# Three of nine batch norm parts moved from VectorE to GpSimd in a graph network kernel

**Trace summary.** One profiled execution on the slowest core, in us unless ns is written; L12 is line 12 of the kernel. 1 busy time (PEld: TensorE's weight loads), 2 busy tenths in 40 slices (PEclk: granted clock), 3 DMA queues, 4 the chain that ended last, 5 costly groups with the idle time before them and its releaser, 6 DMA issues. The chain is left out here.

```text
span 11474.5 us, 161498 instructions
## 1 busy us (share of the span) xinstructions
PE 7290.0 (64%) x48982; PEld 6257.5 (55%) x48982; DVE 5182.5 (45%) x11575; ACT 1319.1 (11%) x2967; POOL 8045.4 (70%) x8453
## 2 busy tenths in 40 slices
PE   3566666665666666411115886666666699799798
PEld 2444444444444444311114885655565589789788
DVE  6535555543455555666763333344444322322322
ACT  3301111110000000111110001111111100100100
POOL 0377777767777777577777775777777677577576
PEclk9878888886777777655557997777777799899899
DMA  7746666666666666200005994444444599799799
GB/s 285 277 131 200 199 197 197 196 194 233 205 227 229 231 233 233 77 1 1 1 1 188 338 338 149 119 121 122 121 122 122 165 337 344 282 335 345 280 347 325
DMA packets 907602, 2308.99 MB, mean 201 GB/s; under 512 B 297965, under 2 KB 508558, under 8 KB 781726
## 3 DMA queue, kind: packets, MB, share of 16 engines
q1 hardware_dynamic: 422654, 1463.61, 34.3%
q0 software_dynamic: 323520, 661.43, 19.7%
q10 hardware_dynamic: 160992, 178.25, 5.0%
HBM read 1727.66 MB, written 574.88 MB: 201 GB/s over the span
## 5 line engine op out<-in xcount | busy, mean ns | idle before, releaser
L897 POOL DMA_INDIRECT BIG<-t_cell,IDX x3330 | 3155.4, 948 | 1526.5 <-issue 1515.2
L1086 PE MATMUL PS<-BIG,OH 128*128 128x273 f32 (+3 forms) x12330 | 3058.9, 406 | 997.9 <-DVE BIG L1918 962.8
L1086 PEld LDWEIGHTS PS<-BIG,OH 128*128 128x128 f32 (+1 forms) x12330 | 2386.3, 224 | 1542.2 <-issue 1146.5
L1172 PE MATMUL PS<-BIG 128*128 128x192 bf16 x25480 | 2317.4, 249 | 264.4 <-DMA BIG<-counts 257.7
L1172 PEld LDWEIGHTS PS<-BIG 128*128 128x128 bf16 x25480 | 2196.2, 99 | 334.5 <-issue 325.2
L897 POOL DMA_INDIRECT BIG<-t_mp,IDX x1755 | 1665.6, 949 | 716.5 <-issue 707.4
L897 POOL DMA_INDIRECT BIG<-t_p,IDX x1665 | 1593.4, 957 | 571.8 <-issue 570.6
L1918 DVE TENSOR_TENSOR BIG<-BIG,PS 128x1280 f32<-128x1280 f32 x666 | 988.9, 1485 | 1486.5 <-DMA BIG<-t_cell,IDX 1486.3
L875 POOL DMA_INDIRECT counts<-BIG x1110 | 1074.8, 968 | 404.0 <-issue 337.7
L1895 DVE TENSOR_TENSOR OH<-REL,PS 128x640 f32<-128x640 f32 (+1 forms) x1467 | 1183.8, 813 | 137.1 <-PE PS L1086 61.5
L1120 PE MATMUL PS<-BIG 128*128 128x128 f32 x3330 | 636.8, 358 | 782.2 <-DVE BIG L1925 773.0
(11 more groups left out here) (222 smaller groups left out, 5169.7 us busy)
## 6 DMA issues: line engine op xcount, KB each, us to landing
BIG<-counts SPq DMA_DIRECT2D x780, 1056.0 KB
t_cell<-BIG SPq DMA_DIRECT2D x196, 1280.0 KB, 5.3
counts<-BIG SPq DMA_DIRECT2D x37, 5568.0 KB, 22.4
BIG<-in_dst_row ACTq DMA_DIRECT2D x333, 240.0 KB
BIG<-t_cell,IDX POOLq DMA_INDIRECT x3330
BIG<-t_mp,IDX POOLq DMA_INDIRECT x1755
BIG<-in_ef ACTq DMA_DIRECT2D x333, 80.0 KB
BIG<-t_p,IDX POOLq DMA_INDIRECT x1665
```

What stands on the lines that cost most here:

```text
L897: nc.gpsimd.indirect_dma_start(to[:, j, :], None, table, bass.IndirectOffsetOnAxis(ap=IDX[:, at, column:column + 1], axis=0)).then_inc(gat ...
L1086: last = nc.tensor.matmul(WIN[:, 0:out_w], hot[:, j * P:(j + 1) * P], src[:, j, :], start=False, stop=(c == CHUNKS - 1 and j == CT - 1))
L1172: last = nc.tensor.matmul(DWIN[win], CB[r][:, m * P:(m + 1) * P], HS[:, r * z.third + m, :], start=(r == 0 and m == 0), stop=(r == THIRDS ...
```

**Old kernel.**

| what | value |
|---|---|
| time, median of 3 | 11469.83 us (11467.54 to 11474.93) |
| the profiled execution | 11476.27 us, span 11474.5 us |
| busy share of the span | PE 64%, PEld 55%, DVE 45%, ACT 11%, POOL 70% |
| indirect gathers from t_mp, three passes (L897) | x1755, 1665.6 us, mean 949 ns |
| 9877 to 9907 us (first batch norm) | DVE busy 29.63 us, ACT 20.99 us, POOL 0.00 us, PE 4.56 us; DMA share 0.62, 220 GB/s |
| 9940 to 10300 us (pass 5) | PE busy 316.73 us, POOL 272.53 us in 288 gathers; DMA share 0.91, 321 GB/s |
| stores of parts of HS | x9, 528.0 KB each, median 4.3 us to landing |
| loads of thirds of the counts | 1056.0 KB each |

**Reference program.**

```python
def _mp_layer(x, src_f, dst_f, ea_f, W, b):
    m = jnp.concatenate([x[dst_f], x[src_f], ea_f], axis=1) @ W.T + b
    agg = jax.ops.segment_sum(m, dst_f, num_segments=n)
    return jax.nn.relu(agg)

def _batchnorm(x, gamma, beta, eps=1e-05):
    mu = x.mean(axis=0)
    var = x.var(axis=0)
    return (x - mu) * jax.lax.rsqrt(var + eps) * gamma + beta
...
h = _mp_layer(x, src_f, dst_f, ea_f, W0, b0)
h = jax.nn.relu(_batchnorm(h, g0, be0))
h = _mp_layer(h, src_f, dst_f, ea_f, W1, b1)
h = jax.nn.relu(_batchnorm(h, g1, be1))
h = _mp_layer(h, src_f, dst_f, ea_f, W2, b2)
```

**Patch.** GpSimd takes parts 2, 5 and 8 of each batch norm: multiply, add and a relu in place, then the rest and the third term, each operation waiting for the one before it (`Links`), 15 in all. VectorE keeps parts 0, 1, 3, 4, 6 and 7, with four operations each. ScalarE makes the first and second term of all nine parts in a fixed order; it leaves out its relu on `H` for GpSimd's parts. SyncE and TensorE wait for the parts on the semaphore of the engine that makes them. GpSimd begins when `bn_var` has been raised a second time, behind the last of the statistics. Left out below: three semaphores at the start of the kernel that are merged into others to make room.

```diff
--- before.py
+++ after.py
@@ -13,6 +13,10 @@
 PAIR = 2
 RING = PAIR * UNIT
 PARTS = 9
+POOL_PARTS = (2, 5, 8)
+POOL_OPS = 15
+POOL_SHIFTED, POOL_REST, POOL_THIRD = (3, 7, 12), (4, 9, 14), (8, 13, 15)
+VECTOR_PARTS = tuple(q for q in range(PARTS) if q not in POOL_PARTS)
 NB = 3
 ROWS_STEP = NB * P
 TAIL = 2
...
@@ -666,7 +668,10 @@
                     hold(sp)
                 if n in (5, 6):
                     for q in range(PARTS):
-                        sp.wait_ge(sem("normed"), PARTS * (n - 5) + q + 1)
+                        if q in POOL_PARTS:
+                            sp.wait_ge(sem("pool_part"), POOL_OPS * (n - 5) + POOL_THIRD[POOL_PARTS.index(q)])
+                        else:
+                            sp.wait_ge(sem("normed"), len(VECTOR_PARTS) * (n - 5) + VECTOR_PARTS.index(q) + 1)
                         hold(sp)
                         sp.dma_start(by_partition(t_mp[n - 4])[:, blocks_in(q), :],
                                      HS[:, blocks_in(q), :]).then_inc(sem("mp_stored"), 16)
@@ -948,8 +953,44 @@
                 pool.wait_ge(phase_done, n + 1)
                 slow_pass(n)
 
+            def norm_parts(l):
+
+                link = Links(pool, sem("pool_part"), l, POOL_OPS)
+                pool.wait_ge(sem("bn_var"), 2 * l + 2)
+                hold(pool)
+
+                def pool_shift(q):
+                    rows = H[:, blocks_in(q), :]
+                    some = [P, rows.shape[1], F]
+                    link(nc.gpsimd.tensor_tensor(rows, rows, STAT[:, 3, :].unsqueeze(1).to_broadcast(some), ALU.mult))
+                    link(nc.gpsimd.tensor_tensor(rows, rows, STAT[:, 2, :].unsqueeze(1).to_broadcast(some), ALU.add))
+                    link(nc.gpsimd.tensor_scalar(rows, rows, 0.0, None, ALU.max))
+
+                def pool_rest(q):
+                    pool.wait_ge(sem("pool_fed"), 2 * THIRDS * l + (1, 3, 5)[POOL_PARTS.index(q)])
+                    link(nc.gpsimd.tensor_tensor(REST[q], H[:, blocks_in(q), :], HS[:, blocks_in(q), 0:F], ALU.subtract))
+
+                def pool_third(q):
+                    some = HS[:, blocks_in(q), :]
+                    pool.wait_ge(sem("pool_fed"), 2 * THIRDS * l + (2, 4, 6)[POOL_PARTS.index(q)])
+                    link(nc.gpsimd.tensor_tensor(some[:, :, 2 * F:3 * F], REST[q], some[:, :, F:2 * F], ALU.subtract))
+
+                first, second, third = POOL_PARTS
+                pool_shift(first)
+                pool_rest(first)
+                pool_shift(second)
+                pool_third(first)
+                pool_rest(second)
+                pool_shift(third)
+                pool_third(second)
+                pool_rest(third)
+                pool_third(third)
+                link.end()
+
             for n in range(len(passes)):
                 per_route(pool, flag, lambda: sum_or_fast(n), lambda: slow_after(n))
+                if n in (4, 5):
+                    norm_parts(n - 4)
 
 
 
@@ -1163,7 +1204,8 @@
                         step, win, r = q // (NB * THIRDS), q // THIRDS % NB, q % THIRDS
                         pe.wait_ge(third_in[r], 16 * (z.thirds // THIRDS * i0 + q // THIRDS + 1))
                         if n > 4 and q < THIRDS:
-                            pe.wait_ge(sem("normed"), PARTS * (n - 5) + PARTS // THIRDS * (q + 1))
+                            pe.wait_ge(sem("normed"), len(VECTOR_PARTS) // THIRDS * (THIRDS * (n - 5) + q + 1))
+                            pe.wait_ge(sem("pool_part"), POOL_OPS * (n - 5) + POOL_THIRD[q])
                         if r == 0 and win in (0, 2) and not (i0 == 0 and step == 0):
                             pe.wait_ge(dense_free, 2 * z.dense_steps * i0 + 2 * step - (1 if win == 0 and step else 0))
                         hold(pe)
@@ -1513,19 +1555,51 @@
             for n in range(len(passes)):
                 per_route(act, flag, lambda: (sum_pass if n in sum_passes else fast_pass)(n), lambda: slow_pass(n))
                 if n in (4, 5):
-                    act.wait_ge(sem("bn_var"), n - 3)
+                    act.wait_ge(sem("bn_var"), 2 * (n - 4) + 1)
                     nc.scalar.activation(STAT[:, 3, :], STAT[:, 2, :], ACT.Sqrt).then_inc(sem("bn_rstd"), 1)
-                    for q in range(PARTS + 1):
-                        if q < PARTS:
-                            act.wait_ge(sem("shifted"), PARTS * (n - 4) + q + 1)
-                            nc.scalar.activation(HS[:, blocks_in(q), 0:F], H[:, blocks_in(q), :], ACT.Relu
-                                                 ).then_inc(sem("relued"), 1)
-                        if q > 0:
-                            rows = H[:, blocks_in(q - 1), :]
-                            act.wait_ge(sem("rest_ready"), PARTS * (n - 4) + q)
-                            nc.scalar.activation(HS[:, blocks_in(q - 1), F:2 * F], REST[q - 1], copy
-                                                 ).then_inc(sem("second_ready"), 1)
+                    full = len(VECTOR_PARTS) * (n - 4)
+
+                    def first_term(q):
+                        on_pool = q in POOL_PARTS
+                        if on_pool:
+                            act.wait_ge(sem("pool_part"), POOL_OPS * (n - 4) + POOL_SHIFTED[POOL_PARTS.index(q)])
+                        else:
+                            act.wait_ge(sem("shifted"), full + VECTOR_PARTS.index(q) + 1)
+                        nc.scalar.activation(HS[:, blocks_in(q), 0:F], H[:, blocks_in(q), :], ACT.Relu
+                                             ).then_inc(sem("pool_fed" if on_pool else "relued"), 1)
+
+                    def second_term(q):
+                        on_pool = q in POOL_PARTS
+                        if on_pool:
+                            act.wait_ge(sem("pool_part"), POOL_OPS * (n - 4) + POOL_REST[POOL_PARTS.index(q)])
+                        else:
+                            act.wait_ge(sem("rest_ready"), full + VECTOR_PARTS.index(q) + 1)
+                        nc.scalar.activation(HS[:, blocks_in(q), F:2 * F], REST[q], copy
+                                             ).then_inc(sem("pool_fed" if on_pool else "second_ready"), 1)
+                        if on_pool:
+                            act.sem_inc(sem("h_relued"), 1)
+                        else:
+                            rows = H[:, blocks_in(q), :]
                             nc.scalar.activation(rows, rows, ACT.Relu).then_inc(sem("h_relued"), 1)
+
+                    first_term(0)
+                    first_term(1)
+                    second_term(0)
+                    first_term(3)
+                    second_term(1)
+                    first_term(2)
+                    first_term(4)
+                    second_term(3)
+                    second_term(2)
+                    first_term(6)
+                    second_term(4)
+                    first_term(5)
+                    first_term(7)
+                    second_term(6)
+                    second_term(5)
+                    second_term(7)
+                    first_term(8)
+                    second_term(8)
 
 
 
...
@@ -2162,7 +2236,7 @@
                     continue
                 ph, l = f"n{n + 1}", n - 4
                 dve.wait_ge(sem("moments"), z.steps * (l + 1))
-                blink = Links(dve, sem("bn_link"), l, 8 + PARTS)
+                blink = Links(dve, sem("bn_link"), l, 9 + len(VECTOR_PARTS))
                 blink(v.tensor_scalar(STAT[:, 0, :], MOMENTS[:, 0:F], 1.0 / z.nodes, None, ALU.mult))
                 blink(v.tensor_scalar(STAT[:, 2, :], MOMENTS[:, F:2 * F], 1.0 / z.nodes, EPS, ALU.mult, ALU.add))
                 blink(v.tensor_tensor(STAT[:, 3, :], STAT[:, 0, :], STAT[:, 0, :], ALU.mult))
@@ -2173,6 +2247,8 @@
                 blink(v.tensor_tensor(STAT[:, 3, :], STAT[:, 3, :], GAM[:, l, :], ALU.mult))
                 blink(v.tensor_tensor(STAT[:, 0, :], STAT[:, 1, :], STAT[:, 3, :], ALU.mult))
                 blink(v.tensor_tensor(STAT[:, 2, :], BET[:, l, :], STAT[:, 0, :], ALU.subtract))
+                tell("bn_var")
+                blink.skip()
                 def shift(q):
                     rows = H[:, blocks_in(q), :]
                     some = [P, rows.shape[1], F]
@@ -2181,24 +2257,24 @@
                                     ).then_inc(sem("shifted"), 1)
 
                 def first_rest(q):
-                    dve.wait_ge(sem("relued"), PARTS * l + q + 1)
+                    dve.wait_ge(sem("relued"), len(VECTOR_PARTS) * l + VECTOR_PARTS.index(q) + 1)
                     v.scalar_tensor_tensor(out=REST[q], in0=H[:, blocks_in(q), :], scalar=0.0,
                                            in1=HS[:, blocks_in(q), 0:F], op0=ALU.max, op1=ALU.subtract
                                            ).then_inc(sem("rest_ready"), 1)
 
                 def third_term(q):
                     some = HS[:, blocks_in(q), :]
-                    dve.wait_ge(sem("second_ready"), PARTS * l + q + 1)
```

(31 more changed lines are left out.)

**Estimate beforehand.** The prediction took VectorE to bound each norm, with later gathering passed on nearly whole. Weighing exclusion against free running, it took 4 us lost a norm, 8 us in all, over the kernel before: 11477 us, range 11453 to 11502.

**Outcome.** About level: a run takes 0.48% more time than it did.

The changed kernel takes 11530.84 us (median of 5 runs, 11525.35 to 11532.96) beside 11469.83 us (five runs too, 11465.33 to 11488.16); the ratio is 1.0048, 95% interval 1.0037 to 1.0059. It is slower by about half a per cent, outside the range of the prediction.

A forecast was written before the change was run, and what follows sets the result against it.

The forecast's parts named there:

- the start of gathering: Behind each norm: GpSimd's gathers, 1.24 us apart, pass a later or earlier start to the kernel's end nearly whole.
- The exclusion of the two engines: In each norm: operations with two inputs in SBUF keep one another out, 20 + 12 to 20 us; six chances in ten.
- 4 us lost a norm: Each batch norm: the middle taken between winning and losing time, 8 us lost in all.
- loss of 2 to 10 us: Each norm, if the engines exclude one another: 32 to 40 us of arithmetic, less some slack behind the last store.
- a gain of 5 us: Each norm, if both engines run freely: 4 to 6 us won, limited by 22 us of stores and counts; kernel 11460 us.
- the slack behind the last store: End of each norm: some slack, given no size, taken off the loss from exclusion.
- 370 GB/s for the transfers: Behind each norm's first part: stores and thirds of the counts, about 8 MB at some 370 GB/s, take 22 us.
- The cost of the relu on GpSimd: GpSimd's parts of each norm: 0.77 us for 704 columns with one input, estimated from casts at 0.83 ns a column.
- The rival named for the slower side: Each norm: exclusion and 1.7 us per two-input GpSimd operation, 20 + 23 us, 13 us more; about 11496 us; slower had 23%.

**Why the prediction was wrong.**

The forecast was no change: 11477 us, at most 11502 us. The kernel took 11530.84 us, and run again 11525.89 us beside 11468.73 us.

**The main cause was in no term of the sum.** About 34 of the 57 us, the larger part, come from the gathers of passes 0 to 4, which the change does not touch. The step that failed is that the prediction took each gather as it was before, 1.24 us apart, put a change of the gathers' own cost at nothing, and let only the start of gathering move. In the changed kernel they start 1258/1257 ns apart instead of 1251/1249 ns: 3330 times 7 ns and 2835 times 8 ns, 46 us. Not all of it counts, as GpSimd also waits for other work within and between the passes: the first norm begins 33.3 us late, and 3.4 us of that are there at the first gather already. The gathers behind the first norm have the old cost again (1249 ns), and in between the trace has two records MODIFY_POOL_CONFIG of GpSimd, at 9913.7 us, ahead of its first tensor_scalar, the relu. The other indirect DMAs of GpSimd in that stretch, 1110 writes to `counts`, did not get slower (1272 ns apart, 1274 ns before). With one tensor_scalar of 0.37 us added ahead of all gathers, the records at the norm were gone, the gathers were back at 1251/1249 ns, and the kernel took 11495.03 us, 31 to 36 us less, at unchanged norms; 57 us of loss less the 23 us that were left are the 34 us. With GpSimd's relu moved to ScalarE the same happened: gathers at 1251/1249 ns, 11492.31 us. Merging three semaphores at the start of the kernel, as the change also does, changed nothing by itself (11471.41 us). That the second group of records goes with the loss is shown; why the gathers ahead of them are the dearer ones in this program is not. In the kernel before, a small tensor_scalar alone at the norm brought the records and no cost, and a small tensor_tensor and a tensor_scalar together made the gathers behind the records slower (1257 ns), not those ahead.

The Trainium skill, "GPSIMD Engine Reference", section on instruction dispatch, says that `ModifyPoolConfig` can load new code for the cores at run time. Whether code was moved is not seen in these traces; they show only that the cost of a gather steps across the stretch with these records.

**The exclusion of the two engines was right, and its cost came out near the top of its range.** The prediction gave six chances in ten that operations with two inputs in SBUF on VectorE and GpSimd's operations keep one another out, and then 32 to 40 us of arithmetic a norm. It took 38.95 us in the first norm, 30.2 us before. The trace shows the turns: 2.27 us for one operation of each engine, of which 1.43 us are GpSimd's on its own and 0.8 us VectorE's. The turns are not all of it: GpSimd's chain ends last, and for 8.4 us of the 38.95 us it sat idle for ScalarE's terms, a wait that was in no term of the sum. With VectorE's factors read from PSUM, so that multiply and add have one input in SBUF, these ran at 0.88 us beside GpSimd and each norm was 4.3 to 4.4 us shorter; that is the test of the cause. The Trainium skill, "SBUF — State Buffer", section on the two sides of the SBUF, describes an exclusive lock between GpSimd and VectorE's operations with two inputs in SBUF. The trace agrees for GpSimd's operations with two inputs: beside them VectorE's took up to 2.40 us with two inputs in SBUF and 0.88 us with one. It differs for the relu, where the page has the lock held for the whole instruction: the relu ran from 9913.81 to 9916.31 us, and in that time VectorE's multiply, stretched by some 0.6 us, ended at 9915.84 us, and an add with two inputs began at 9915.88 us and took its usual 0.89 us.

**The step from there to the loss failed in its average.** The prediction set 4 us lost a norm, where the middle of its loss of 2 to 10 us is 6 us and six tenths of that less four tenths of a gain of 5 us is 1.6 us; the slack behind the last store that it took off came from no row. Its gain also rested on 370 GB/s for the transfers, where 358 GB/s was the mean of the 33 us behind the norm before. The loss was 10.5 and 11.5 us (from VectorE's reciprocal, at the start of the norm, to the next gather 49.1 and 49.2 us, before 38.6 and 37.7 us). In the first norm that is 8.7 us of arithmetic, and behind it no slack but 1.5 us more. The last store leaves 0.1 us behind the last operation in both kernels, but SyncE then waits 6.6 us for the stores to land, and before 4.8 us. A load of counts of 1056 KB was issued 3.8 us ahead of that store, and before 5.2 us ahead of it; whether that is the reason was not tested. Both norms make 22 us, and the version with the small tensor_scalar ahead of the gathers shows the same: 23 us over before, ratio 1.0020 (1.0011 to 1.0030). With the 33.3 us ahead of the first norm the 22 us make 55 us, and the two traces are 54.5 us apart.

**The cost of the relu on GpSimd was mis-sized.** The sum had 0.77 us for one input of 704 columns, drawn out from casts of 99 and 128 columns. The tensor_scalar took 2.49 us, of which some 0.5 us is waiting for VectorE: where the VectorE operation ahead of it had an input in PSUM it took 1.96 to 1.99 us. For two inputs the sum had 0.8 to 1.5 us; without a wait for VectorE the third term took 1.43 us and multiply and add 1.67 and 1.69 us.

**The rival named for the slower side** had 1.7 us for each operation with two inputs and 11496 us. By its size it comes near the norms (11495 us without the slow gathers), in part by luck: it had 43 us of arithmetic where 38.95 us were measured, and nothing behind it, where 1.5 us came on top.

**What to carry to other kernels.**

When work is moved to an engine, look at that engine's other instructions too: 7 to 8 ns more on each of 6165 gathers that nobody touched outweighed the work that was moved. If GpSimd gets a kind of operation that it did not have, compare the spacing of its DMA starts before and behind any MODIFY_POOL_CONFIG record, and try the new kind once ahead of the gathers, which here brought 31 to 36 us back. Moving an elementwise operation from VectorE to GpSimd won nothing here, since both read two tensors from SBUF: they take turns, and the sum of both counts.

**What the runs showed of the hardware.**

- GpSimd's indirect gathers have one of two costs in otherwise equal code, 1249 to 1251 or 1257 to 1258 ns apart, constant over thousands of gathers (3 ns more each in one long execution), and each step from one to the other lies across MODIFY_POOL_CONFIG records. The 1110 indirect writes to `counts` do not share the step (1274 and 1272 ns). The first tensor_scalar behind such records took 2.50 us and the others 2.49 us, so the records themselves cost nothing that shows.
- A tensor_scalar of 128 x 704 float32 on GpSimd took 2.49 us where the VectorE operation ahead of it had two inputs in SBUF and 1.96 to 1.99 us where one of these was in PSUM, more than a tensor_tensor of the same size alone, 1.43 us. The Trainium skill, "GPSIMD Engine Reference", section "Engine selection", has operations with one input at roughly line rate; for tensor_scalar these runs decide otherwise, as VectorE's operations of that size, with two inputs, took 0.88 us.
- A row of GpSimd or VectorE in the profile shows the time from issue to end, waits for the other engine included: operations of 1.43 and 0.8 us both read as 2.2 to 2.4 us.
